# Attention with an adjacency bias: new steps for the weighted sums, chunks, copies and divisions

### What does this kernel compute?

```python
q = (x @ Wq.T).reshape(B, N, 12, 32)          # x: (16, 512, 384), float32
k = (x @ Wk.T).reshape(B, N, 12, 32)
v = (x @ Wv.T + bv).reshape(B, N, 12, 32)
a = einsum('bhnd,bmhd->bhnm', q, k) * 384 ** -0.5 + adj[:, None]
a = where(all(a == 0, axis=-1)[..., None], -inf, a)
a = nan_to_num(softmax(a, axis=-1))
o = einsum('bhnm,bmhd->bnhd', a, v).reshape(B, N, 384)
y = x + o @ Wo.T + bo
return (y - mean(y)) / sqrt(var(y) + 1e-5)    # over the last axis
```

### What does the change do?

Only lists change. The four key tiles of each weighted sum get other steps, the K, Q, V and output chunks and the small ones are shifted by up to a few steps, VectorE copies 44 units instead of 46 and other ones, and the steps of the adjacency sums, reciprocals, divisions and roundings of the output are shifted. (`O_PIECE` is 7, so that line is the same as before.)

```diff
 CHUNKS = [
-    ((0, 0, 1), "v", 0, 0, 1), ((0, 0, 2), "v", 1, 0, 0), ((3, 4, 5), "v", 2, 0, 1), ((6,), "lin", 1, 0, 0),
-    ((7, 8, 10), "v", 3, 0, 1), ((10, 12, 12), "k", 2, 0, 0), ((14, 15, 15), "q", 2, 0, 1), ((19,), "lin", 2, 0, 0),
-    ((19,), "r", 0, 0, 1), ((23, 24, 25), "k", 0, 1, 0), ((27, 28, 29), "q", 0, 1, 1), ((31, 34, 37), "k", 1, 1, 1),
-    ((32,), "lin", 0, 1, 0), ((37,), "r", 1, 0, 0), ((39, 40, 41), "q", 1, 1, 1), ((43,), "lin", 1, 1, 0),
-    ((43, 44, 47), "k", 2, 1, 1), ((46, 49, 49), "v", 0, 1, 0), ((51,), "r", 2, 0, 0), ((54, 55, 55), "v", 1, 1, 1),
-    ((56, 59, 60), "v", 3, 1, 0), ((57, 57, 59), "v", 2, 1, 1), ((61, 62, 64), "q", 2, 1, 1), ((67,), "r", 0, 1, 1),
-    ((70,), "lin", 2, 1, 0), ((71, 73, 74), "o", 0, 0, 0), ((75, 77, 79), "o", 1, 0, 1), ((76, 78, 81), "o", 2, 0, 0),
-    ((83,), "r", 1, 1, 1), ((86, 87, 87), "o", 3, 0, 0), ((91,), "r", 2, 1, 1),
+    ((0, 0, 0), 'v', 0, 0, 1),
+    ((2, 3, 4), 'v', 1, 0, 0),
+    ((4, 5, 6), 'v', 2, 0, 1),
+    ((7,), 'lin', 1, 0, 0),
+    ((8, 10, 11), 'v', 3, 0, 1),
+    ((9, 11, 15), 'k', 2, 0, 0),
+    ((13, 13, 16), 'q', 2, 0, 1),
+    ((21,), 'lin', 2, 0, 0),
+    ((20,), 'r', 0, 0, 1),
+    ((23, 24, 26), 'k', 0, 1, 0),
+    ((25, 27, 28), 'q', 0, 1, 1),
+    ((31, 32, 36), 'k', 1, 1, 1),
+    ((30,), 'lin', 0, 1, 0),
+    ((33,), 'r', 1, 0, 0),
+    ((37, 39, 40), 'q', 1, 1, 1),
+    ((42,), 'lin', 1, 1, 0),
+    ((42, 44, 47), 'k', 2, 1, 1),
+    ((43, 45, 50), 'v', 0, 1, 0),
+    ((52,), 'r', 2, 0, 0),
+    ((51, 53, 54), 'v', 1, 1, 1),
+    ((55, 56, 61), 'v', 3, 1, 0),
+    ((57, 58, 60), 'v', 2, 1, 1),
+    ((62, 62, 63), 'q', 2, 1, 1),
+    ((68,), 'r', 0, 1, 1),
+    ((68,), 'lin', 2, 1, 0),
+    ((72, 72, 74), 'o', 0, 0, 0),
+    ((74, 76, 77), 'o', 1, 0, 1),
+    ((77, 79, 80), 'o', 2, 0, 0),
+    ((83,), 'r', 1, 1, 1),
+    ((86, 87, 87), 'o', 3, 0, 0),
+    ((92,), 'r', 2, 1, 1),
 ]
 FIRST_CHUNKS = [("k", 0), ("q", 0), ("k", 1), ("lin", 0), ("q", 1)]
-PV_AT = [[18, 19, 19, 22], [20, 20, 22, 22], [17, 17, 21, 21], [18, 19, 21, 22], [18, 18, 19, 21], [9, 11, 13, 14]]
+PV_AT = [[18, 18, 20, 20], [20, 21, 21, 21], [18, 18, 22, 22], [17, 19, 23, 23], [19, 19, 19, 22], [10, 10, 13, 13]]
 VECTOR_READS_AFTER = 1
-W_ROUNDED_AT = {2: 5, 4: 6, 12: O_PIECE}
-ADJ_SUM_AT = [5, 12, 52, 58]
-RECIP_AT = [15, 30, 46, 62, 79, 88]
-DIVIDE_AT = [23, 39, 56, 71, 85, 93]
-ROUND_AT = [23, 39, 56, 76, 85, 94]
-VECTOR_UNITS = [0, 3, 8, 10, 12, 17, 20, 23, 24, 25, 28, 29, 31, 32, 35, 37, 39, 40, 41, 43, 45, 47, 48, 50, 53, 54,
-                57, 61, 63, 64, 65, 66, 67, 69, 71, 72, 76, 77, 79, 82, 84, 85, 89, 91, 92, 94]
+W_ROUNDED_AT = {2: 5, 4: 6, 12: 7}
+ADJ_SUM_AT = [6, 12, 49, 62]
+RECIP_AT = [16, 31, 48, 63, 79, 89]
+DIVIDE_AT = [25, 37, 56, 71, 85, 94]
+ROUND_AT = [24, 41, 56, 74, 86, 93]
+VECTOR_UNITS = [0, 3, 4, 8, 12, 13, 15, 16, 17, 18, 19, 20, 21, 23, 25, 26, 28, 30, 33, 38, 40, 44, 45, 47, 55, 56, 58, 59, 63, 65, 66, 67, 70, 71, 75, 76, 80, 82, 83, 84, 87, 90, 92, 93]
 def unit(u):
```

### What does the profiler show before the change?

How to read it: one execution, slowest core, us unless ns; L and a number is a source line. 1 busy time by engine, 2 the same in 40 slices (tenths; PEclk the granted TensorE clock), 3 DMA queues, 4 the chain that set the end, 5 groups by cost and what they waited for, 6 DMA issues and landing times.

```text
span 163.6 us, 3454 instructions; the slowest of 8 cores (161.9 to 163.6 us)
## 1 busy us (share of the span) xinstructions
PE 155.5 (95%) x1023; PEld 114.2 (70%) x1023; DVE 129.2 (79%) x331; ACT 120.0 (73%) x291; POOL 51.5 (31%) x92
## 2 busy tenths in 40 slices
PE   7899999997999999999999999999999999999960
PEld 2377789885656878567885779984499945867760
DVE  0447489798557999848988889989799997998793
ACT  3457479989969998877986868966779867995200
POOL 2004203103899582000330002940000783641112
PEclk9999999999999999999999999999999999999999
DMA  4797999993299002568549800002950012010022
GB/s 138 218 285 192 256 245 166 273 238 81 54 274 240 14 4 64 128 182 179 160 101 227 193 0 0 4 2 64 201 119 4 0 50 96 4 50 0 4 96 96
DMA packets 10674, 19.23 MB, mean 118 GB/s; under 512 B 1696, under 2 KB 4768, under 8 KB 10656
## 3 DMA queue, kind: packets, MB, share of 16 engines
q1 hardware_dynamic: 10656, 19.01, 46.6%
HBM read 8.00 MB, written 1.57 MB: 58 GB/s over the span
## 4 chain that ended last, share of the span: by engine, by line
PE 85%; ACT 4%; DMA 4%; DVE 2%; issue 2%; SPq 1%; POOLq 0%; POOL 0%; ACTq 0%; DVEq 0%
PE turn_bank L599 27%; PE chunk_bank L491 21%; PE o_bank L619 14%; PE score_bank L588 13%; DMA x_cols<-x_t 4%; PE score_bank L491 3%; PE chunk_bank L570 2%; PE score_bank L582 2%; PE o_bank L491 1%; ACT p_rows L717 1%; PE chunk_bank L545 1%; PE chunk_bank L522 1%; DVE kq_parts L832 1%; PE turn_bank L522 1%; ACT kq_parts L731 1%
## 5 line engine op out<-in xcount | busy, mean ns | idle before, releaser
L717 ACT ACTIVATE p_rows<-p_rows,neg_max 128x512 f32<-128x512 f32 x96 | 68.6, 717 | 8.5 <-DVE neg_max L810 8.0
L810 DVE CUSTOM_DVE_ANT_0 p_rows<-score_bank,adj_rows 128x512 f32<-128x512 f32 x96 | 63.5, 681 | 0.5 <-PE score_bank L588 0.5
L599 PEld LDWEIGHTS turn_bank<-ident,p_rows 128*128 128x128 f32 x384 | 45.7, 140 | 22.5 <-ACT p_rows L717 8.7
L599 PE MATMUL turn_bank<-ident,p_rows 128*128 128x128 f32 x384 | 59.0, 276 | 0.3 <-ACT p_rows L717 0.3
L765 ACT ACTIVATE pt<-turn_bank 128x512 f32<-128x512 f32 x50 | 29.6, 592 | 16.4 <-PE turn_bank L599 15.9
L588 PE MATMUL score_bank<-kq_stack 96*128 96x512 f32 x92 | 40.3, 438 | 0.6 <-DMA kq_stack<-kq_parts 0.6
L949 DVE COPY pt<-turn_bank 128x512 f32<-128x512 f32 x46 | 31.7, 689 | 10.3 <-PE turn_bank L599 9.6
L619 PE MATMUL o_bank<-pt,v_rows 128*32 128x512 f32 (+1 forms) x224 | 24.6, 540 | 0.0
L588 PEld LDWEIGHTS score_bank<-kq_stack 96*128 96x128 f32 x92 | 17.4, 189 | 2.1 <-issue 1.3
L717 ACT ACTIVATION_READ_ACCUMULATOR p_rows<-p_rows,neg_max 128x1 f32 x96 | 18.2, 190 | 0.0
L434 POOL TENSOR_TENSOR ot_lo<-o_cols,ot_hi 128x512 fp32r<-128x512 f32 x3 | 3.9, 1290 | 31.1 <-ACT ot_hi L756 31.1
(11 more groups left out here) (111 smaller groups left out, 208.6 us busy)
## 6 DMA issues: line engine op xcount, KB each, us to landing
kq_stack<-kq_parts SPq DMA_DIRECT2D x72, 128.0 KB, 3.8
adj_rows<-adj SPq DMA_DIRECT2D x8, 256.0 KB, 6.3
x_cols<-x_t SPq DMA_DIRECT2D x6, 256.0 KB, 8.3
resid<-x SPq DMA_DIRECT2D x2, 768.0 KB, 6.6
out<-resid SPq DMA_DIRECT2D x8, 192.0 KB, 1.9
pt<-w SPq DMA_DIRECT2D x6, 192.0 KB, 6.3
pt<-w SPq DMA_DIRECT2D x1, 576.0 KB, 8.4
resid<-w SPq DMA_DIRECT2D x1, 576.0 KB, 5.4
```

Of the source, the lines that this page charges most:

```text
L599: last = pe.transpose(turn_bank[u % TURN_BANKS][:, m * P:(m + 1) * P], p_rows[:, u % SLOTS, m * P:(m + 1) * P], ident[:, :])
L717: nc.scalar.activation(p_rows[:, u % SLOTS, :], p_rows[:, u % SLOTS, :], ACT.Exp, bias=neg_max[:, u:u + 1], scale=-1.0, accum_out=row_sum[ ...
L810: nc.vector.tensor_tensor_reduce(p_rows[:, u % SLOTS, :], score_bank[u % SCORE_BANKS][:, :], adj_rows[:, t, :], -1.0, BIG, ALU.add, ALU.mi ...
```

### How fast was the old version?

| what | value |
|---|---|
| median of 3 runs | 166.25 us (166.01 to 168.73) |
| the profiled execution's own time | 165.49 us |
| its span on the slowest core | 163.6 us |
| spans of the 8 cores | 161.9 to 163.6 us |
| TensorE (PE) busy | 155.5 us, 95% |
| weight loads (PEld) busy | 114.2 us, 70% |
| VectorE (DVE) busy | 129.2 us, 79% |
| ScalarE (ACT) busy | 120.0 us, 73% |
| GpSimd (POOL) busy | 51.5 us, 31% |
| chain that ended last, TensorE's share | 85% |

### What did the forecast say?

The prediction took TensorE to bound the kernel where the change acts, busy 23.16 of the 24 us from 36 to 60 us. From 166.25 us it took 1.4 for entries and 0.3 for moves: 164.6 us, between 162.7 and 166.7 us.

### Faster or slower?

Change in run time: -0.85%.

| what | before | after |
|---|---|---|
| median time | 166.81 us | 164.81 us |
| ratio after to before | | 0.9915 (95% interval 0.9894 to 0.9937) |
| span of core 0 | 163.6 us | 161.4 us |
| median span of the 8 cores, profiled execution | 163.35 us | 161.65 us |

The change makes the kernel faster by 0.85%, 1.4 us; the median core of the profiled executions ends 1.7 us earlier. The medians are of all 21 executions on each side, while the ratio leaves out those in which cores of one die ran longer at a lower granted clock, so the ratio is the figure to go by. In the profiled execution of after, core 7, which ended last, was granted a clock of 0.93 from 12 to 36 us, so core 0 is read here on both sides, at a clock of 1.00 in that stretch.

A forecast was written before the change was run, and what follows sets the result against it.

The forecast's parts named there:

- Entries: TensorE's starts into groups of key tiles in the weighted sums: 0.28 us each, five fewer before the last sum, 1.4 us gained.
- The moves: All shifted work besides the entries, counting only through TensorE's waits: 0.3 us of net gain.
- VectorE's run of copies from unit 15 to 21: Units 15 to 21 copied in one run, freeing ScalarE for exponentials where TensorE idles 0.84 us, from 36 to 60 us.
- a wait of 0.3 us: Second batch's second K chunk begins three steps, not two, behind the Q chunk's end in its bank, removing 0.3 us.
- The prediction's slower end: Three to four added waits of 0.8 us each outweigh the entries, ending at about 167.5 us.
- tight bank and reciprocal gaps: Second reciprocal transpose two steps behind its reciprocals, not seven; two banks reused one step after filling; part of the 167.5 us risk.
- VectorE's seven copies: The run of copies for units 15 to 21, which with the tighter gaps could add waits of 0.8 us each.

### Why was the prediction right in the sum and where a step missed?

**The main cause.** Two things, of about a microsecond each, made the kernel faster. Before the last sum, TensorE now enters the weighted sums 13 times and not 18, and its stretch from the first transposes of unit 17, ahead of all weighted sums, to its last matmul takes 114.0 us in place of 115.0, on all eight cores. And ahead of that stretch a wait of TensorE for an exponential is gone, 1.1 us on seven of the eight cores: ScalarE now reads the first batch's third K chunk three steps after it rounds the output weights, and no longer in the same step. The measured change is 0.9915 (0.9894 to 0.9937), 1.4 us, with 1.7 us in the median core's span.

**Entries: right in kind, too large in sum.** The prediction priced an entry at 0.28 us, as the first key tile's 0.13 us and 0.15 us on the transposes behind, and five at 1.4 us. That an entry has a price of its own is shown by adding some with every tile left on its step. Nine more in the kernel after made that stretch of TensorE 3.0 us longer, six more in the kernel before 2.0 us: 0.34 and 0.33 us each, the first with 0.3 us of idle time in all. But the five that the change saves gave 1.0 us. Counted from each matmul's start to the next one's, 0.7 us of it lie in the sums themselves, as predicted; the transposes and scores around them gave 0.4 us and not 0.75, and the chunks take 0.1 us more. TensorE is recorded idle there for at most 0.1 us before and after, so no trace tells what holds the transposes and scores, and that stays open.

The Trainium skill, "TensorEngine Tiling (Array Packing)", section "Tiling Modes", says "Changing tiling mode (not just tile) drains the TensorE". The traces agree that a change has a price: the weighted sums run as 128x32 tiles between full-array transposes and scores, and each visit that was added cost about 0.33 us. That it is spent in a drain, no run here shows.

**The moves: right net size, wrong account.** The prediction took them as a term of its own, 0.3 us of gain beside the entries. That step failed. It held that VectorE's run of copies from unit 15 to 21 would free ScalarE in the stretch from 36 to 60 us, where TensorE idled 0.84 us, and that the chain of work that ended last ran on TensorE there nearly without a break. In fact that chain was off TensorE from 35.1 to 40.5 us, and the idle time was over when the transposes of unit 15 began, before the first of those copies. The new list of copies up to step 21, put alone into the kernel before, gave 0.9989 (0.9959 to 1.0019): nothing. What helped was the first batch's third K chunk, which the prediction put at nothing. Its new steps, with those of the Q chunk behind it, put alone into the kernel before, took the wait of 1.1 us away and gave 0.9974 (0.9947 to 1.0). The second batch's K chunk was expected to lose a wait of 0.3 us. That wait is gone from the trace after, but it was one of the weight loads alone: behind unit 17 TensorE itself hardly waited, so there was next to nothing to gain.

**The parts do not add.** With the 13 groups alone put into the kernel before (one sum left at its old steps) the time rose from 165.81 to 168.87 us; with the 18 groups and their divisions put back into the kernel after, it was 1.0188 times that of before; with the old copies in the kernel after, 1.0227; with most of the new groups, copies and divisions but the old chunks and reciprocals, 1.0271. Each of these has part of the change and is 1.9 to 2.7% slower than before. A copy, chunk reading or division that no longer fits the step of the sums holds TensorE: with the groups alone, 4.7 us pass between the end of the fifth sum and the next transposes.

**What was given back.** The two gains make 2.1 us, the median span gained 1.7. In the profiled execution of after, four cores wait 0.2 to 1.8 us for the DMA that stacks K and Q, in that of before one core, 0.6 us. In the profiled executions of all versions, two to four cores wait for it where the first batch's third K and Q chunks stand on the new steps, and one to three where they stand on the old ones. With one such execution of each version, that does not tell whether the moves bring this wait about.

**Luck in the sum.** The forecast of 1.7 us against 1.4 us measured is nearer than its terms. The entries gave 1.0 us and not 1.4, and the 0.3 us for the moves stood for a wait of 1.1 us that the prediction did not see, less what was given back; the misses nearly cancel.

**The risk that did not come.** The prediction's slower end, 167.5 us, had three or four waits of 0.8 us from tight bank and reciprocal gaps and from VectorE's seven copies. In the kernel after, TensorE itself never waits for an exponential in its transposes, on any core. The danger was real all the same, as the partial changes at 168.9 to 171.2 us show. One of the named gaps did hold TensorE in one of them: with the 18 groups back in the kernel after, it waited 1.3 us for a bank that is reused one step after it was filled. With the new groups, three tiles of a weighted sum fill that step.

### What carries over to other kernels?

Count how often TensorE enters and leaves matmuls that use only part of the array: here a visit that was added cost about 0.33 us, and each of the five that were saved gave 0.2 us. When work is gathered on an in-order engine, set the copies, readings and divisions of the other engines anew with it: here four versions with only some of the new lists were 1.9 to 2.7% slower than no change, though the early chunks alone and the early copies alone were not. To price one suspected cost, split it in place, without moving anything to another step. And look at every core before a wait is sized: the wait of 1.1 us on seven cores was 0.3 us on core 0, the core first read.

### What was not expected of the hardware?

The price of an entry depends little on what follows: in the chains, transposes behind a group take 0.15 us more, scores 0.19 us more, and the first tile 0.13 us. And two ScalarE jobs in one step, the reading of a K chunk in 0.7 us and a rounding of weights in 1.2 us, held TensorE by 1.1 us although ScalarE was busy only 73% of the span.
